# Moving transfers from the SyncE queue to the GpSimd queue, and folding the last low-rank term, in a seven-product LoRA kernel

### Which function is being tuned?

```python
# x: (8, 512, 2048) float32; W: (2048, 2048); rank 16; one adapter number per batch element
def _L0_cond_ref(x, A, B, adapter_ids):
    Bx = jnp.einsum('bni,bri->bnr', x, B[adapter_ids])
    return jnp.einsum('bnr,bor->bno', Bx, A[adapter_ids]) * SCALING      # 1.0

def _L1_cond_ref(x, adapter_indices, W, lora_A, lora_B):
    base_out = jnp.einsum('bsi,io->bso', x, W)
    xr = jnp.einsum('bsi,bir->bsr', x, lora_A[adapter_indices])
    return base_out + jnp.einsum('bsr,bro->bso', xr, lora_B[adapter_indices]) * SCALING

x = x + _L0_cond_ref(x, L0_cond_A, L0_cond_B, itok_B_3_7)
x = x + _L1_cond_ref(x, itok_B_0_15, L1_cond_W, L1_cond_lora_A, L1_cond_lora_B)
```

### Which lines change?

- GpSimd issues the transfers whose address is read at run time (adapter tables), the small reloads (`load_in`, `load_lr`, `load_j`), and every store of an output or staging tile. SyncE issues the loads of x and of weights, the reloads of `c_kept` and the stores of `w_sum`, and at the start all x and weight loads directly one after another.
- In P5 the low-rank matmul is in the accumulation of the tile. The ScalarE copy of the bank and the late matmul are gone; VectorE adds the finished bank to `u3` and to `u2`. To make up for it, the low-rank weights of P3 have those of P5 subtracted (`lr_less`, one VectorE operation of 128x1024 and four small loads for each pair).
- The S2 sum of pair 0's P6 is written to the upper half of `u3` instead of into the ring.
- The fix alternates between two PSUM banks.
- The `g` matmuls, the late adapter load and some small steps stand earlier in pair 0.

```diff
-    lr_plan = [(0, 1, 0, unit(0, P4, 5)), (0, 1, 1, unit(0, P3, 5)), (0, 0, 0, unit(0, P5, 5)),
+    lr_plan = [(0, 1, 0, unit(0, P3, 2)), (0, 1, 1, unit(0, P3, 5)), (0, 0, 0, unit(0, P5, 5)),
...
-        return {P2: p > 0, P4: p > 0, P3: True}.get(o, False)
+        return {P2: p > 0, P4: p > 0, P3: True, P5: True}.get(o, False)
...
+        stage_all = sb("stage_all", [P, STAGES, N])
+        stage = [stage_all[:, i, :] for i in range(STAGES)]
+        lr_more = stage_all[:, 0:2, :].rearrange("p s n -> p (s n)")
+        s2 = [u3[:, 4 + 2 * i:6 + 2 * i, :] for i in range(2)]
...
+        def w_tile(n):
+
+            if n // UNITS == P6:
+                return s2[n % 2]
+            return w_raw[main_raw(n)]
...
         @block.gpsimd
...
             def store_stage(use):
...
-                sp.dma_start(dst, stage[s % STAGES][:, :]).then_inc(stage_stored[s % STAGES], 16)
+                pool.dma_start(dst, stage[s % STAGES][:, :]).then_inc(stage_stored[s % STAGES], 16)
...
             def store_last(p, m):
-                sp.wait_ge(*bank_free(tile(p, P5, m)))
-                sp.dma_start(yT[(2 * p + 1) * C + UNITS + m, :, :], u3[:, m, :]).then_inc(u3_stored[m], 16)
-                sp.wait_ge(c12_done, UNITS * p + m + 1)
-                sp.dma_start(yT[(2 * p + 1) * C + m, :, :], u2[:, m, :]).then_inc(u2_stored[m], 16)
+                pool.wait_ge(c22_done, UNITS * p + m + 1)
+                pool.dma_start(yT[(2 * p + 1) * C + UNITS + m, :, :], u3[:, m, :]).then_inc(u3_stored[m], 16)
+                pool.wait_ge(*bank_free(tile(p, P5, m)))
+                pool.dma_start(yT[(2 * p + 1) * C + m, :, :], u2[:, m, :]).then_inc(u2_stored[m], 16)
...
+            pool.dma_start(ids[:, 0, :], ids0).then_inc(ids_loaded, 16)
+            pool.dma_start(ids[:, 1, :], ids1).then_inc(ids_loaded, 16)
+            pool.wait_ge(ids_loaded, 32)
+            for b in range(NB):
+                pool.dma_start(a0_raw[:, b, :, :], A0n[bass.ds(id0(b), 1), :, :, :].rearrange("a p c r -> (a p) c r")
+                               ).then_inc(a0_loaded, 16)
             load_in(0)
             for b in range(NB):
+                pool.dma_start(a1_raw[:, b, :, :], A1[bass.ds(id1(b), 1), :, :, :].rearrange("a p c r -> (a p) c r")
+                               ).then_inc(a1_loaded, 16)
...
         @block.sync
...
             def raw_free(r):
...
+                    elif (p, o) == (0, P6):
+                        sp.wait_ge(presum_done, presums.index(n) + 1)
                     else:
                         sp.wait_ge(w_ready, n + 1)
-                elif o != P1:
+                elif o == P1:
+                    sp.wait_ge(w_stored[r % RAWS], 16 * s3_stores[r])
+                else:
                     sp.wait_ge(presum_done, presums.index(n) + 1)
-                for s, k in kept.values():
-                    if s == r:
-                        sp.wait_ge(w_stored[s % RAWS], 16 * k)
...
             load_x(0, X11, 0)
             load_raw(0)
             load_x(0, X11, 1)
             load_raw(2)
-            sp.wait_ge(ids_loaded, 32)
-            load_in(0)
-            for b in range(NB):
-                sp.dma_start(a0_raw[:, b, :, :], A0n[bass.ds(id0(b), 1), :, :, :].rearrange("a p c r -> (a p) c r")
-                             ).then_inc(a0_loaded, 16)
             load_x(0, X11, 2)
             load_raw(1)
...
-            def copy_last(p, m):
-                t, s = tile(p, P5, m), stage_at["tmp", p, m]
-                act.wait_ge(tile_done, t + 1)
-                act.wait_ge(*stage_free(s - STAGES))
-                act.copy(stage[s % STAGES][:, :], y_ps[t % BANKS][:, :]).then_inc(last_copied, 1)
...
             def w_add(n):
...
+                    if (p, o) == (0, P6) and u > 1:
+                        dve.wait_ge(s2_stored[u % 2], 16 * (u // 2))
...
             def add_last(p, m):
-                dve.wait_ge(last_lr_done, UNITS * p + m + 1)
+                dve.wait_ge(tile_done, t + 1)
                 dve.wait_ge(added, bank_free(tile(p, P3, m))[1])
-                dve.tensor_tensor(u3[:, m, :], y_ps[t % BANKS][:, :], u3[:, m, :], ALU.add).then_inc(added, 1)
-                dve.wait_ge(last_copied, UNITS * p + m + 1)
-                dve.tensor_tensor(u2[:, m, :], u2[:, m, :], stage[s % STAGES][:, :], ALU.add).then_inc(c12_done, 1)
+                dve.tensor_tensor(u3[:, m, :], bank[:, :], u3[:, m, :], ALU.add).then_inc(c22_done, 1)
+                dve.tensor_tensor(u2[:, m, :], bank[:, :], u2[:, m, :], ALU.add).then_inc(added, 1)
...
+            def lr_less(i):
+
+                dve.wait_ge(lr_loaded, 64 * (i + 1))
+                dve.wait_ge(lr_more_loaded, 64 * (lr_plan[i][0] + 1))
+                dve.tensor_tensor(lr_raw[:, :], lr_raw[:, :], lr_more, ALU.subtract).then_inc(lr_less_done, 1)
...
-            def last_lr(p, m):
-                pe.wait_ge(last_copied, UNITS * p + m + 1)
-                lr_out(p, P5, m, y_ps[tile(p, P5, m) % BANKS], False).then_inc(last_lr_done, 1)
...
-                lr_out(0, P4 if q >= UNITS else P2, q % UNITS, j_ps, True).then_inc(fix_mm_done, 1)
+                lr_out(0, P4 if q >= UNITS else P2, q % UNITS, (j_ps, p_ps)[q % 2], True).then_inc(fix_mm_done, 1)
```

More of the change, by code:

```diff
@@ L76, in second_raw @@
         return (raw_of[n] + 1) % RAWS
[L79 to L84, removed]
+    s3_stores, stores = {}, [0] * RAWS
+    for u in range(UNITS):
+        r = raw_of[u] + 1
+        stores[r % RAWS] += 1
+        s3_stores[r] = stores[r % RAWS]
     presums = [n for n in range(LAST) if two_blocks(*at(n)[:2]) or diagonal(*at(n))]
@@ L96, in lora_residual_program @@
                 stage_plan += [("pst", half, g)] if p == 0 else []
-        stage_plan += [("tmp", p, m) for m in range(UNITS)]
     stage_at = {use: s for s, use in enumerate(stage_plan)}
-    lr_plan = [(0, 1, 0, unit(0, P4, 5)), (0, 1, 1, unit(0, P3, 5)), (0, 0, 0, unit(0, P5, 5)),
+    lr_plan = [(0, 1, 0, unit(0, P3, 2)), (0, 1, 1, unit(0, P3, 5)), (0, 0, 0, unit(0, P5, 5)),
                (0, 0, 1, unit(1, P1, 2))]
     for p in range(1, PAIRS):
-        lr_plan += [(p, 0, 0, unit(p, P1, 5)), (p, 0, 1, unit(p, P7, 6)), (p, 1, 0, unit(p, P4, 5)),
+        lr_plan += [(p, 0, 0, unit(p, P1, 5)), (p, 0, 1, unit(p, P7, 6)), (p, 1, 0, unit(p, P3, 2)),
                     (p, 1, 1, unit(p, P3, 5))]
@@ L107, in lora_residual_program @@
     lr_split_at = {use[3]: i for i, use in enumerate(lr_plan)}
-    lr_load_at = {use[3] - (2 if i == 4 else 3): i for i, use in enumerate(lr_plan)}
+    lr_load_at = {use[3] - (2 if i == 4 or use[1:3] == (1, 0) else 3): i for i, use in enumerate(lr_plan)}
     join_at = {unit(p, P2, 2) if p else unit(0, P4, 1): 2 * p for p in range(PAIRS)}
@@ L211, in lora_residual_program @@
         w_stored = [sem(f"w_stored{i}") for i in range(RAWS)]
+        s2_stored = [sem(f"s2_stored{i}") for i in range(2)]
         stage_stored = [sem(f"stage_stored{i}") for i in range(STAGES)]
@@ L288, in stage_free @@
         def stage_free(s):
[L290 to L293, removed]
+            return stage_stored[s % STAGES], 16 * (s // STAGES + 1)
         def lr_w_free(i):
@@ L366, in load_in @@
+                return pool.value_load(ids[0:1, 1, b:b + 1], min_val=0, max_val=NA1 - 1)
             def load_in(b):
                 if b:
-                    sp.wait_ge(in_ready, 2 * b)
+                    pool.wait_ge(in_ready, 2 * b)
                 for which, src, a in ((0, B0, id0(b)), (1, A1, id1(b))):
-                    sp.dma_start(in_raw[:, which, :, :], src[bass.ds(a, 1), :, :, :].rearrange("a p c r -> (a p) c r")
+                    pool.dma_start(in_raw[:, which, :, :], src[bass.ds(a, 1), :, :, :].rearrange("a p c r -> (a p) c r")
@@ L375, in load_lr @@
                 if i == 0:
-                    sp.wait_ge(b1_copied, 16 * NB)
-                    sp.wait_ge(a0_ready, 4 * len(P_PRODUCTS))
-                else:
-                    sp.wait_ge(lr_ready, i)
-                for g in range(2):
-                    sp.wait_ge(*stage_free(stage_at["pst", half, g]))
+                    pool.wait_ge(b1_copied, 16 * NB)
+                    pool.wait_ge(a0_ready, 4 * len(P_PRODUCTS))
+                else:
+                    pool.wait_ge(lr_ready, i)
+                for h in ((0, 1) if b else (half,)):
+                    for g in range(2):
+                        pool.wait_ge(*stage_free(stage_at["pst", h, g]))
                 for c in range(4):
-                    sp.dma_start(lr_raw[2 * R * c:2 * R * (c + 1), :], lrw[2 * p + b, :, half * HD:(half + 1) * HD]
-                                 ).then_inc(lr_loaded, 16)
+                    pool.dma_start(lr_raw[2 * R * c:2 * R * (c + 1), :], lrw[2 * p + b, :, half * HD:(half + 1) * HD]
+                                   ).then_inc(lr_loaded, 16)
+                if (b, half) == (1, 0):
+                    for s in range(2):
```

(154 more changed lines are left out.)

153 lines of the change are left out of this document (23 added, 130 removed).

### Where does the old version spend its time?

How to read it: one execution, slowest core, us unless ns; L and a number is a source line. 1 busy time by engine, 2 the same in 40 slices (tenths; PEclk the granted TensorE clock), 3 DMA queues, 4 the chain that set the end, 5 groups by cost and what they waited for, 6 DMA issues and landing times.

```text
span 1438.8 us, 15687 instructions
## 1 busy us (share of the span) xinstructions
PE 1378.1 (96%) x6016; PEld 1132.1 (79%) x6016; DVE 808.4 (56%) x937; ACT 423.1 (29%) x494; POOL 0.7 (0%) x6
## 2 busy tenths in 40 slices
PE   5999869999988999999998999999999999999997
PEld 3888758888866788888877888888877888888886
DVE  3455654456675555555766455556666455554665
ACT  2332131222332332233223422233223422233232
POOL 0000000000000000000000000000000000000000
PEclk8999989999999999999999999999999999999999
DMA  7873753457786543456685333445767333234555
GB/s 248 286 241 134 237 186 133 125 175 264 239 291 201 169 146 102 155 158 218 238 284 173 94 116 132 146 142 203 249 231 261 97 117 122 91 100 147 191 205 175
DMA packets 90749, 259.71 MB, mean 181 GB/s; under 512 B 13108, under 2 KB 18356, under 8 KB 90548
## 3 DMA queue, kind: packets, MB, share of 16 engines
q1 hardware_dynamic: 90676, 258.71, 53.6%
HBM read 211.42 MB, written 48.30 MB: 181 GB/s over the span
## 4 chain that ended last, share of the span: by engine, by line
PE 84%; DMA 5%; DVE 5%; SPq 2%; issue 2%; ACT 1%; DVEq 0%; ACTq 0%
PE y_ps L1002 75%; PE lr_ps L928 4%; PE p_ps L975 3%; DMA w_raw<-in_W 2%; DMA w_sum<-w_raw 2%; PE y_ps L949 2%; DMA stage<-c_kept 1%; DVE w_raw L677 1%; ACT w_hi L532 1%; DVE u L758 1%; DVE w_lo L691 1%; DVE u L756 1%; DVE stage L830 0%; DVE w_raw L686 0%; SPq L360 0%
## 5 line engine op out<-in xcount | busy, mean ns | idle before, releaser
L1002 PE MATMUL y_ps<-b_hi,w_hi 128*128 128x512 f32 x1792 | 703.3, 392 | 38.1 <-DVE w_lo L691 30.3
L1002 PE MATMUL y_ps<-b_lo,w_hi 128*128 128x512 f32 x1792 | 701.0, 391 | 0.0
L1002 PE MATMUL y_ps<-b_hi,w_lo 128*128 128x512 f32 x1792 | 700.9, 391 | 0.0
L691 DVE TENSOR_TENSOR w_lo<-w_raw,w_hi 128x1024 fp32r<-128x1024 f32 x224 | 274.3, 1225 | 465.8 <-ACT w_hi L532 465.6
L532 ACT CAST w_hi<-w_raw 128x1024 fp32r<-128x1024 f32 x224 | 235.9, 1053 | 945.7 <-PE y_ps L1002 490.6
L1002 PEld LDWEIGHTS y_ps<-b_hi,w_hi 128*128 128x128 f32 x1792 | 338.7, 189 | 115.0 <-DVE w_lo L691 34.1
L1002 PEld LDWEIGHTS y_ps<-b_hi,w_lo 128*128 128x128 f32 x1792 | 338.7, 189 | 71.0
L1002 PEld LDWEIGHTS y_ps<-b_lo,w_hi 128*128 128x128 f32 x1792 | 338.9, 189 | 70.3
L704 DVE TENSOR_TENSOR b_lo<-x_raw,b_hi 128x1024 fp32r<-128x1024 f32 x112 | 136.5, 1219 | 0.0
L543 ACT CAST b_hi<-x_raw 128x1024 fp32r<-128x1024 f32 x112 | 117.4, 1048 | 3.1 <-DMA x_raw<-in_xT 3.1
L677 DVE TENSOR_TENSOR w_raw<-w_raw 128x1024 f32<-128x1024 f32 x72 | 87.9, 1221 | 42.2 <-DMA w_raw<-w_sum 22.8
(11 more groups left out here) (57 smaller groups left out, 422.4 us busy)
## 6 DMA issues: line engine op xcount, KB each, us to landing
w_raw<-in_W SPq DMA_DIRECT2D x208, 512.0 KB, 4.0
w_raw<-w_sum SPq DMA_DIRECT2D x96, 512.0 KB, 3.9
x_raw<-in_xT SPq DMA_DIRECT2D x64, 512.0 KB, 5.4
out_y<-u SPq DMA_DIRECT2D x64, 256.0 KB, 3.9
out_y<-stage SPq DMA_DIRECT2D x64, 256.0 KB
w_sum<-w_raw SPq DMA_DIRECT2D x16, 512.0 KB, 6.3
lr_raw<-lrw SPq DMA_DIRECT2D x64, 128.0 KB, 5.0
c_kept<-stage SPq DMA_DIRECT2D x16, 256.0 KB
```

The source lines that it names most:

```text
L691: dve.tensor_tensor(w_lo[n % 2][:, :, :], w_raw[main_raw(n)][:, :, :], w_hi[n % 2][:, :, :].bitcast(F32), ALU.subtract).then_inc(w_ready, 1)
L1002: last = pe.matmul(bank[:, :], w[n % 2][:, c, t * P:(t + 1) * P], x[:, 2 * j + c, :], start=(j == 0 and c == 0 and w is w_hi and x is b_hi ...
```

### How long did it take before?

| | before |
|---|---|
| time, median of 3 | 1436.71 us (1436.03 to 1437.17) |
| the profiled execution's own time | 1440.5 us |
| its span | 1438.8 us |
| PE busy | 1378.1 us (96%) |
| DVE busy | 808.4 us (56%) |
| ACT busy | 423.1 us (29%) |
| GpSimd busy | 0.7 us |
| DMA | 259.71 MB, mean 181 GB/s |
| mean granted TensorE clock | 0.988 |

### What happened to the run time?

The edit saved 2.5% of the run time.

| | before | after |
|---|---|---|
| time, median of 4 runs each, side by side | 1436.94 us (1436.03 to 1442.85) | 1401.59 us (1400.45 to 1402.70) |
| ratio, 95% interval | | 0.9745 (0.9718 to 0.9773) |
| the profiled execution's own time | 1440.5 us | 1402.34 us |
| its span | 1438.8 us | 1400.7 us |
| mean granted TensorE clock | 0.988 | 0.993 |

The kernel became 35.4 us faster.

A forecast was written before the change was run, and what follows sets the result against it. The prediction took the kernel as bound by TensorE, matmuls filling 96% of the span, so only holes and slow-clock time could be won: 9 + 13 + 7 + 9 + 3 = 41 us, so 1396 us, range 1383 to 1413.

The forecast's parts named there:

- the start: Start of the kernel: most of the 8.3 us wait for the split adapter table and a little slow clock go, 9 us.
- pair 0's P6: 15.1 us idle plus 5 us of slow clock, through stores holding a ring slot; 7 us left, 13 us won.
- pair 1's P1: Product with the fix, 7.5 us idle: two banks and loads that don't queue behind stores give 7 us.
- P5 ends: Weight load issued after SyncE's store waits, late matmul delays adds; 4.6 us idle in one stretch, three ends give 9 us.
- The last P5: End of the kernel, 7.7 us idle: 3 us won, its final adds and store stay.
- The rival of the prediction: GpSimd transfers start and finish late, tiles free late, early start saturates DMA: about 1448 us; chance of slower 0.04.

### Why was the prediction right or wrong?

The prediction was 1396 us (1383 to 1413), 41 us of gain; 1401.6 us and 35.4 us were measured, inside the range. It was a sum over stretches. Here it is beside what the two traces have, by the same TensorE instructions in both (they lie 38.1 us apart; the rows are rounded):

| stretch | forecast, us | measured, us |
|---|---|---|
| start, to the end of pair 0's P1 | 9 | 1.8 |
| pair 0's P6 | 13 | 18.0 |
| from there to the start of pair 1's P1, with the first P5 end | 3 | 2.6 |
| pair 1's P1 | 7 | 10.3 |
| the next two P5 ends | 3 and 3 | 2.4 and 3.8 |
| the last products of pair 3 and the end | 3 | -0.6 |

The total came out nearer than its terms: a start put far too high and a P6 and P1 put too low made up for each other, and that was luck.

- **The main cause** of the gain is pair 0's P6, 18.0 of the 38.1 us. Before, SyncE's one queue of loads stood still there for two reasons: a ring tile of weights came free only when the sum made in it had been stored (a turn of 7.2 us against 5.44 us of matmuls), and in the middle SyncE read eight adapter numbers and issued eight table copies (10.5 us). With both put back into the changed kernel it took 1423.9 us, 20.1 us more, and P6 had its old hole again (36.57 us of TensorE in a stretch of 52 against 36.88 before and 52.00 after). Put back alone they cost 9.6 and 6.9 us. That is about half of the gain.
- **A second cause** is that SyncE no longer waits for results in order to store them. With the output and staging stores put back on SyncE, and nothing else, the kernel took 1413.05 us, 11.6 us more. Not all of that is what the kernel before lost: 4.2 us is a wait in pair 0's P3 for an added table load that the kernel before does not have. 5.4 us came in the last unit of pair 1's P1, where the reload of a kept result stood in SyncE's queue behind a store and its wait, and 2.0 and 2.5 us at the P5 ends of pairs 1 and 2; 4.4 us came back at the very end. So this cause is smaller than the 11.6 us, and what it and the first leave of the gain is not fully accounted for: pair 1's P1 holds most of it.
- **P6 was under-sized.** The prediction left 7 of the 20 us that it took for lost there, because a unit moves 1.5 MB in 5.4 us, more than the 262 GB/s of the busiest of its rows. That was no ceiling: the stretch from 143.84 to 187.40 us after the change has TensorE busy throughout at a DMA share of 0.82 and 288 GB/s. The trace of before already had 274 GB/s in its window from 52 to 104 us and 291 GB/s in one of the 40 slices of its page. And the loss was not 20 us. A clock of 0.90 over 52 us was priced at 5 us, but TensorE was idle for part of that time: its 152 matmuls of the stretch took 36.88 us, and at 5.44 us for 24 they take 34.5 us. So the slow clock cost some 2.4 us (an estimate) beside the 15.1 us of idle time, near the 18.0 us that came back.
- **The step that failed is the start.** The prediction said that most of the 8.3 us wait for the split adapter table would go with the table transfers on GpSimd and x and weights issued at once, and took 9 us. The start gave 1.8 us, and the wait went from 8.3 to 8.2 us. What held the table's split before was as the prediction read it: the next x and weights were issued at 14.5 and 15.0 us, behind SyncE's eight reads, and VectorE, which works in order, got to the split behind them, at 25.7 us. After, weights were there early (ScalarE casts the next ones at 12.8 us and not at 21.6 us), but the table itself had become late. The numbers, issued by GpSimd at 1.6 us beside 4 MB of x and weights, landed at 7.6 us; the eight table loads were issued from 9.1 to 17.5 us, where SyncE had issued them from 6.5 to 14.1 us; and the last took 6.2 us. With the numbers loaded by SyncE ahead of x, that wait was 1.6 us and the kernel took 1398.25 us, 4.6 us less by the ratios and 4.4 us less at the end of P1 by the traces. The clock did not recover with the change either (0.90 over the first 52 us in both kernels); with the numbers early it was 1.00.
- **Pair 1's P1** was put at 7 us and gave 10.3 us. It was priced from the 7.5 us of idle time in one window that ends at 468 us, while the product went on to 484.7 us. Of its two reasons, loads that don't queue behind stores and a second bank, the first is shown for 5.4 us. The second was not tested alone. In the middle units, where before lost 9.9 us, putting the stores back changed no more than 0.3 us. There the kernel before waited 7.4 us for its single bank and also had small reloads in SyncE's queue, and which of the two mattered is open.
- **P5 ends.** They gave what was said. But that the late low-rank matmul delays the adds bore next to nothing there: with the folding undone alone the kernel took 1402.91 us, 1.0 us more, inside the interval, and the ends of pairs 1 and 2 changed by 0.5 and 0.1 us. With the stores back on SyncE they lose 2.0 and 2.5 us. The folding has a price too, 0.4 to 0.9 us in each pair's P3. The weight load of 7.03 us that the prediction put behind SyncE's store waits was issued at 748.65 us, when VectorE had finished a weight sum (747.35 us, 1.15 us long); the last store ahead of it was issued at 747.38 us.
- **The last P5** was put at 3 us out of 7.7 us of idle time; the stretch lost 0.6 us. Most of those 7.7 us were no wait inside P5: TensorE's last matmul, a late low-rank one, ended at 1433.0 us and the span at 1438.8 us, a tail of 5.8 us, and the waits come to 1.8 us. After, the tail is 8.7 us (1392.0 to 1400.7), and with SyncE issuing the stores 4.0 us. From the last matmul of the weights the tail grew by 2.0 us, which is more than the 1.3 us that TensorE gained ahead of it.

The rival of the prediction, that transfers issued by GpSimd start late and hold tiles, was right in kind in some places: the numbers at the start, the tail, and the small loads of P3. In between, a store of `u` took 6.4 us to land (median) where it had taken 3.9 us, and no compute engine is seen waiting for it. The Trainium skill, "DMA: Bandwidth & Descriptors", section "Issuing engines are not separate DMA queues", says that issuing on several engines only saves the time that the sequencer takes to start the transfers. What moving the stores saved here was more than that: with the stores back, one reload stood behind a store's wait and TensorE lost 5.4 us, where the time to issue one transfer is 0.33 us.

### What carries over to other kernels?

Where loads are on the chain of waits, look for those whose issue follows a store's wait or a read of a register in the same queue, and move these, or the buffer that they hold, elsewhere: that gave 18.0 us in one product here. When a serial list is moved to another engine, what waits for the end of the list gains nothing if the list now starts later or runs slower, so its first links (here the numbers) have to start early. Before idle time of a last stretch is priced, split it into waits and the tail behind the last matmul, and don't take the highest rate that a kernel reached for a ceiling: 262 GB/s in the rows looked at, 291 GB/s in a finer slice, 288 GB/s held for 43 us afterwards. When a part is undone alone, compare stretch by stretch with the kernel before, or the cost of a new interaction counts as a gain of the change.

### What did the runs show of the hardware that was not expected?

The span of the kernel after goes on for more than 4 us after the last byte has moved. Its windows at the end (us, busy time of PE, PEld, DVE, ACT and POOL, granted clock, DMA share, GB/s):

```profile
1395.00:1396.00 1.00, 0.00 (x0) 0.00 (x0) 0.00 (x0) 0.00 (x0) 0.00 (x0) 0.67 0.82 316
...
1400.00:1401.00 1.00, 0.00 (x0) 0.00 (x0) 0.00 (x0) 0.00 (x0) 0.00 (x0) 0.50 0.00 0
```

With the stores issued by SyncE:

```profile
1410.00:1411.00 1.00, 0.00 (x0) 0.00 (x0) 0.00 (x0) 0.00 (x0) 0.00 (x0) 1.00 0.61 229
1411.00:1412.00 1.00, 0.00 (x0) 0.00 (x0) 0.00 (x0) 0.00 (x0) 0.00 (x0) 0.82 0.00 0
```

There data moves until within a microsecond of the end at 1411.6 us; with GpSimd's stores it stops by 1396 us and the end is at 1400.7 us. From TensorE's last matmul to the end it is 8.7 to 8.8 us in all five profiles with GpSimd's stores and the folding, 9.9 us with the folding undone, and 4.0 us with SyncE's stores. What fills those microseconds no record shows, and it was not tried further; a kernel with its last few stores on SyncE and the others on GpSimd was not run.

Issuing one transfer took GpSimd 0.54 us and SyncE, when nothing held it up, 0.33 us, and the loads of the numbers took 5.0 to 5.3 us from issue to landing when GpSimd issued them; issued by SyncE ahead of x, their piece in the chain is 1.15 us long. Part of that may be their place ahead of 4 MB of other loads, which the runs do not separate from the issuing engine. The Trainium skill, "DMA: Bandwidth & Descriptors", section "Specifications", gives about 1 us to the first byte on the GpSimd path and 0.6 us on SyncE's; the direction agrees, and the 4 us between the two cases here is more than that.
